# Odd groups' logits on ScalarE, and the eighth tile normalised by ScalarE between the halves of its step

## Chip, cores and metric

The kernel runs on one core of a Trainium2 chip. The metric is the time of one execution on the device in microseconds; runs are told by their median. Everything is float32.

## What is computed

The input x is one image of 512 x 512 positions with 128 channels. A triangle-like mixing layer is followed by a mixture of 64 experts with eight tokens each per image row; only what matters is shown.

```python
def conv(xn):                       # xn = layer norm of x over the channels, eps 1e-6
    a = sigmoid((xn @ Wa1 + ba1) * (xn @ Wa2 + ba2))        # 16 channels
    b = sigmoid((xn @ Wb1 + bb1) * (xn @ Wb2 + bb2))
    g = sigmoid(xn @ Wg + bg)                               # 128 channels, the gate
    z = einsum('bikc,bkjc->bijc', a, b)
    return g * (layernorm(z) @ Wz + bz)
x = x + conv(layernorm(x))
t = tokens(x)                                               # 512*512 tokens
logits = layernorm(t) @ gate_w.T + gate_b                   # 64 experts
probs = softmax(logits, over all tokens)
vals, idx = top_k(probs, 8)                                 # per expert
# gather, pool, two expert matmuls with gelu between, scatter_add into t
```

## The kernel before

The image is cut into 256 groups of eight tiles; a tile is 128 positions by 128 channels. Five engines run a program each (`sync`, `gpsimd`, `scalar`, `vector`, `tensor`), and semaphores written out by hand set the order. All instructions of an engine run in the order of its program, so an instruction that waits holds all behind it. Software pipelining is by lag: in step n an engine works on group n, on n-1, and so on.

**First pass** (`phase1`, `body1`). SyncE loads x of group n into one of eight buffers `x_in`. VectorE takes the statistics of the eight tiles (line 853) and, for two groups at a time, the chain `norm_op` that makes scale and bias (`norm1`, `norm_ready`). GpSimd normalises tiles 0 to 6 in place (line 523; `xn_low` after tile 3, `xn_high` after tile 6); tile 7 is VectorE's own (line 897, `xn_own`), three steps behind its statistics. TensorE does in step n two halves: in each it transposes four tiles of group n (line 1304) and, interleaved, projects four tiles of group n-1 (line 1307). Before half 1 it waits for `xn_high` and `xn_own` of group n; before either half for ScalarE's copy `xT1` of the same half of the group before (`xt_ready`) and the copy `proj` of the one before that (`p1_ready`). ScalarE does per half, in this order: the gate's sigmoid (line 661) and the copy of the projections (line 665), both of group n-1 and after `proj_ready` of this half, then the copy `xT1` of the transposes of group n (line 670). At the end of its step it takes the sigmoid of a's and b's product (line 678), after VectorE's product (line 848). In steps 4 to 11 of each 16 TensorE also transposes two channels of a (line 1322) after half 1.

The waits of TensorE that the text speaks of are lines 1293 to 1297:

```python
for half in range(2):
    if loads:
        pe.wait_ge(xn_low if half == 0 else xn_high, n + 1)
        if half == 1:
            pe.wait_ge(xn_own, n + 1)
```

**Second pass** (`phase2`, `body2`), eight steps a round. VectorE multiplies h by the gate in two halves (lines 997, 1005; `gated_low`, `gated`), GpSimd adds x (lines 589, 591; `y_ready`), VectorE takes the statistics of y (line 1032) and a chain for its root per two groups (`chain2`, `yroot`). TensorE transposes y (line 1371), ScalarE copies it (line 721, `yT`), TensorE makes the logits (line 1378), VectorE multiplies them by the root (line 1026, `logit`), TensorE transposes them (line 1407), VectorE takes the eight largest and their places (lines 1013, 1017), ScalarE the exponential (line 730). Beside it TensorE makes z for the next slab (line 1336), which VectorE takes (`take_z`), and h (line 1349). `h_psum` is one step ahead of VectorE.

**Tail.** The best eight per expert are found, their rows fetched by indirect DMA (line 622), normalised, pooled, sent through the expert (lines 1440, 1456; `weight1` loaded during the last slab, `weight2` in the tail), and written back. Comparisons of token numbers (line 1211, matrices `same`) find rows that were chosen twice. Line 625 and 626 clear `pooled1` and `hidden4`.

Of the kernel before, what the change touches and what calls it, by code (L numbers as in the profile page):

```python
# [9 lines left out]
ALU = mybir.AluOpType  # L10
# [42 lines left out]
def build(nc, x, Wa1, ba1, Wa2, ba2, Wb1, bb1, Wb2, bb2, ln2_g, ln2_b, Wg, bg, Wz, bz,  # L53
# [32 lines left out]
    with ctx:  # L86
# [187 lines left out]
        gated = sem("gated")  # L274
        y_ready = sem("y_ready")
# [220 lines left out]
        def _(pool):  # L496
# [84 lines left out]
            def body2(r, h, rr):  # L581
                for u in range(U2):
                    n = r * U2 + u
                    if valid(n):
# [4 lines left out]
                        G.tensor_tensor(yg[:, s, 0:HT], yg[:, s, 0:HT], xg[:, s, 0:HT], ALU.add)  # L589
# [23 lines left out]

            pool.wait_ge(cell_ready, 1)
# [10 lines left out]
            G.memset(pooled1, 0.0).then_inc(cleared, 1)  # L625
            G.memset(hidden4, 0.0).then_inc(cleared, 1)
# [9 lines left out]
        def _(act):  # L636
# [8 lines left out]


            def body1(r):
                for u in range(U1):
# [22 lines left out]
                    m, v = n - 2, (u - 2) % U1  # L671
                    if valid(m):
                        act.wait_ge(prod_ready, m + 1)
                        rm = chunk_of(r, u, 2)
# [82 lines left out]
        def _(dve):  # L757
# [70 lines left out]
            def body1(r):  # L828
                for u in range(U1):
# [64 lines left out]
                    m, v = n - 3, u - 3  # L894
                    if valid(m):
                        dve.wait_ge(norm_ready, (r * (U1 // 2) + v // 2) + 1)
                        V.tensor_scalar(x_in[:, v % NX1, GT - 1], x_in[:, v % NX1, GT - 1],
                                        norm1[:, v // 2 % 2, 0, v % 2 * GT + GT - 1:v % 2 * GT + GT],
                                        norm1[:, v // 2 % 2, 1, v % 2 * GT + GT - 1:v % 2 * GT + GT],
                                        ALU.mult, ALU.add).then_inc(xn_own, 1)  # L900
# [54 lines left out]
            def root2_op(i, par, base):  # L955
# [10 lines left out]
            def body2(r, h, rr):  # L966
                for u in range(U2):
# [7 lines left out]
                    def chain(*ops):  # L975
                        if chains:
                            for i in ops:
                                root2_op(i, cpar, cbase)
# [40 lines left out]
                    if valid(k):  # L1019
# [16 lines left out]
                    if bn:  # L1036
                        dve.wait_ge(y_ready, n + 1)
# [20 lines left out]
                    if u == 3:  # L1058
                        finish(9)
                    stats(4)  # L1060
# [142 lines left out]
            for k in range(K // 2):  # L1203
                V.tensor_scalar(diag[:, k], ident[:, :], got[:, 0, k:k + 1], None, ALU.mult)
            V.drain().then_inc(diag_ready, 1)
            dve.wait_ge(tok_row_psum, 1)
            V.tensor_copy(tok_row, psum[:, 0, :].rearrange("p (k q) -> p k q", q=P))
            V.drain()
            for s in range(K // 2):
                for t in range(K // 2):  # L1210
                    V.tensor_scalar(same[:, s, t], tok_row[:, t], got[:, 0, s:s + 1], None, ALU.is_equal)  # L1211
            V.drain()
            for t in range(K // 2):
                V.tensor_tensor(same_before[:, t], same[:, t, t], before, ALU.mult)
            V.drain().then_inc(same_ready, 1)

# [18 lines left out]
            dve.wait_ge(count_psum, 1)  # L1235
            V.tensor_scalar(tok_wf, psum[:, 5, 0:K // 2], 1.0, float(2 * N * N), ALU.min, ALU.mult)
            V.drain()
            V.tensor_tensor(tok_wf, tok_wf, got[:, 0], ALU.add)
            V.drain()
            V.tensor_copy(tok_w, tok_wf)  # L1240
# [18 lines left out]
            V.drain().then_inc(ht_ready, 1)  # L1259
            dve.wait_ge(o_psum, 1)  # L1260
# [12 lines left out]
        def _(pe):  # L1273
# [219 lines left out]
```

## Time and profile before

| | |
|---|---|
| median of 3 runs | 2919.0 us (2917.62 to 2920.76) |
| the profiled execution | 2909.0 us, span 2907.3 us |
| TensorE matmul, weight load | 2459.2, 2059.6 us busy |
| VectorE | 2511.9 us |
| ScalarE | 1338.0 us |
| GpSimd | 1836.7 us |
| granted TensorE clock | 0.95 of full on the mean |
| indirect fetch, issue to landing | 2.3 us (median of eight) |

PE is TensorE's matmuls, PEld its weight loads, DVE VectorE, ACT ScalarE, POOL GpSimd, SPq the DMA issues of SyncE. The share of busy time is a mean over passes with different limits, so the windows by pass tell more than the totals. Ends of matmuls are modelled. A row of windows gives the stretch in us from the span's start, its length, the busy time of PE, PEld, DVE, ACT and POOL with the number of instructions in parentheses, the granted clock as a share of full speed, the DMA share and GB/s.

### The profile page before, as it was taken

How to read it: one execution, taken by the hardware profiler on the slowest of the kernel's cores; microseconds unless marked ns; L12 is line 12 of the kernel's file. 1: busy time of each engine (PE TensorE's matmuls, PEld its weight loads, DVE VectorE, ACT ScalarE, POOL GpSimd, SP SyncE). 2: the span in 40 equal slices, each digit the busy share in tenths (PEclk: the TensorE clock that was granted, in tenths of full speed). 3: DMA queues.
4: the chain of work that ended last, by engine and by line, in shares of the span. 5: the costliest groups of instructions: out<-in, count | busy, mean ns of one | idle time of the engine just before them, and what ended most of it. 6: DMA issues, size and time to landing. Idle time of an engine off the chain costs nothing. (4 is left out here: it accounts for less than half of the span.)

```text
span 2907.3 us, 73777 instructions
## 1 busy us (share of the span) xinstructions
PE 2459.2 (85%) x16595; PEld 2059.6 (71%) x16595; DVE 2511.9 (86%) x9891; ACT 1338.0 (46%) x3008; POOL 1836.7 (63%) x2714
## 2 busy tenths in 40 slices
PE   5999999999999977888888888888888888877716
PEld 4888888888888865776767766666767777666514
DVE  6999999999999952999899998899999999999950
ACT  3877777777777751333333333333333333333300
POOL 5988888888888854665566655555556656555420
PEclk9999999999999988999999999999999999899957
DMA  5988888888888854887778877778878878799806
GB/s 169 286 278 279 275 276 276 274 279 277 274 280 278 276 205 132 292 291 264 271 272 271 283 269 253 256 262 275 276 262 282 283 267 283 253 328 335 301 25 236
DMA packets 276382, 763.57 MB, mean 263 GB/s; under 512 B 45594, under 2 KB 78812, under 8 KB 275932
## 3 DMA queue, kind: packets, MB, share of 16 engines
q1 hardware_dynamic: 246988, 740.20, 75.8%
q10 hardware_dynamic: 28560, 19.35, 2.3%
q8 instruction: 104, 1.70, 0.2%
q14 instruction: 218, 1.79, 0.2%
q0 software_dynamic: 512, 0.53, 0.1%
HBM read 472.00 MB, written 287.97 MB: 261 GB/s over the span
## 5 line engine op out<-in xcount | busy, mean ns | idle before, releaser
L523 POOL TENSOR_SCALAR arena<-arena 128x128 f32<-128x128 f32 x1792 | 859.7, 493 | 198.1 <-DVE arena L826 198.1
L1307 PE MATMUL psum<-w_all,arena 128*128 128x192 f32 x4096 | 910.2, 328 | 0.1
L589 POOL TENSOR_TENSOR arena<-arena 128x512 f32<-128x512 f32 x256 | 326.1, 1274 | 614.3 <-DVE arena L997 405.9
L721 ACT ACTIVATE arena<-psum 128x1024 f32<-128x1024 f32 x256 | 262.0, 1023 | 856.2 <-PE psum L1378 846.5
L1307 PEld LDWEIGHTS psum<-w_all,arena 128*128 128x128 f32 x4096 | 627.8, 194 | 39.2 <-ACT arena L670 0.4
L1304 PE MATMUL psum<-ident,arena 128*128 128x128 f32 x2048 | 566.8, 277 | 80.3 <-ACT arena L670 57.7
L1032 DVE BATCH_NORM_STATS2 arena<-arena 128x6 f32<-128x128 f32 x2048 | 504.4, 282 | 31.8 <-POOL arena L591 27.6
L853 DVE BATCH_NORM_STATS2 arena<-arena 128x6 f32<-128x128 f32 x2048 | 506.5, 279 | 0.4 <-issue 0.3
L1378 PE MATMUL psum<-w_exp,arena 128*128 128x64 f32 x4096 | 501.1, 277 | 0.0
L1378 PEld LDWEIGHTS psum<-w_exp,arena 128*128 128x128 f32 x4096 | 495.0, 198 | 0.0
L1304 PEld LDWEIGHTS psum<-ident,arena 128*128 128x128 f32 x2048 | 288.6, 141 | 132.3 <-issue 122.0
L1349 PE MATMUL psum<-arena 64*128 64x512 f32 x1024 | 299.3, 662 | 69.9 <-DVE arena L1005 68.2
L591 POOL TENSOR_TENSOR arena<-arena 128x512 f32<-128x512 f32 x256 | 323.6, 1264 | 7.0 <-DVE arena L1005 7.0
L670 ACT ACTIVATE arena<-psum 128x512 f32<-128x512 f32 x512 | 311.3, 608 | 10.2 <-PE psum L1304 10.2
L661 ACT ACTIVATE arena<-psum 128x512 f32<-128x512 f32 x512 | 302.9, 592 | 18.0 <-PE psum L1307 10.2
L1407 PEld LDWEIGHTS psum<-ident,arena 128*128 128x128 f32 x1024 | 123.0, 148 | 253.3 <-DVE arena L1026 218.2
L1407 PE MATMUL psum<-ident,arena 128*128 128x128 f32 x1024 | 168.8, 291 | 158.0 <-ACT psum L730 158.0
L1336 PEld LDWEIGHTS psum<-b_flat,arena 128*128 128x128 f32 x1024 | 190.8, 196 | 144.3 <-issue 113.0
L1336 PE MATMUL psum<-b_flat,arena 128*128 (+1 forms) x1024 | 263.7, 403 | 29.9 <-DMA arena<-aT_dram 23.8
L1371 PE MATMUL psum<-ident,arena 128*128 128x128 f32 x2048 | 285.0, 285 | 0.7 <-POOL arena L591 0.6
L1371 PEld LDWEIGHTS psum<-ident,arena 128*128 128x128 f32 x2048 | 248.8, 149 | 3.8 <-issue 2.5
L678 ACT ACTIVATE b_flat<-arena 128x256 f32 (+1 forms) x256 | 106.9, 418 | 243.7 <-DVE arena L848 243.3
(186 smaller groups left out, 3273.9 us busy)
## 6 DMA issues: line engine op xcount, KB each, us to landing
arena<-in_x_dram SPq DMA_DIRECT2D x512, 512.0 KB, 5.0
gate_dram<-arena SPq DMA_DIRECT2D x256, 512.0 KB, 5.3
arena<-gate_dram SPq DMA_DIRECT2D x256, 512.0 KB, 5.8
out_dram<-arena SPq DMA_DIRECT2D x256, 512.0 KB, 3.2
arena<-aT_dram SPq DMA_DIRECT2D x128, 256.0 KB, 5.3
aT_dram<-arena SPq DMA_DIRECT2D x64, 256.0 KB, 2.6
b_flat<-in_L_ffn_weight_dram ACTq DMA_DIRECT2D x64, 256.0 KB, 5.5
b_flat<-in_L_ffn_weight_dram SPq DMA_DIRECT2D x32, 512.0 KB, 11.0
```

The costliest lines, as they stand in the source:

```text
L523: norm = G.tensor_scalar(x_in[:, s, t], x_in[:, s, t], norm1[:, par, 0, i + t:i + t + 1], norm1[:, par, 1, i + t:i + t + 1], ALU.mult, ALU ...
L589: G.tensor_tensor(yg[:, s, 0:HT], yg[:, s, 0:HT], xg[:, s, 0:HT], ALU.add)
L591: G.tensor_tensor(yg[:, s, HT:GT], yg[:, s, HT:GT], xg[:, s, HT:GT], ALU.add).then_inc(y_ready, 1)
L661: A.activation(g_out[:, v % 4, half * HT:(half + 1) * HT].rearrange("p (b t) c -> p b t c", b=2), banks[:, :, :, 4 * C:], ACT.Sigmoid).the ...
L670: A.activation(xT1[:, half], psum[:, half, :], ACT.Copy, bias=1.0).then_inc(xt_ready, 1)
L853: last = V.bn_stats(st1[:, u // 2 % 2, u % 2 * GT + t], x_in[:, u % NX1, t])
L1032: last = V.bn_stats(st2[:, u // 2 % 2, u % 2 * GT + t], yg[:, u % NX, t])
L1304: xt = PE.transpose(psum[:, half, t * P:(t + 1) * P], x_in[:, u % NX1, half * HT + t], ident[:, :])
L1307: pr = PE.matmul(psum[:, 2 + 2 * half + t // 2, at:at + 4 * C + CZ], xT1[:, half, t * P:(t + 1) * P], w_all[:, :], start=True, stop=True)
L1336: last = PE.matmul(psum[:, bank, 0:SLAB], at_in[:, slot, k], ba_all[:, k, c, z_cols(slab)], start=(k == 0), stop=(k == KB - 1))
L1371: last = PE.transpose(psum[:, 2 + t // HT, t % HT * P:(t % HT + 1) * P], yg[:, v % NX, t], ident[:, :])
L1378: last = PE.matmul(psum[:, 4 + v % 2, t * E:(t + 1) * E], yT[:, t * P:(t + 1) * P], w_exp[:, :], start=True, stop=True)
```

## The change

In the first pass tile 7 of group n is normalised by ScalarE, in its step n after the copy `xT1` of half 0, by an activation Identity with scale and bias per partition; VectorE's instruction goes. ScalarE's sigmoid of a and b lags three groups instead of two. In the second pass, of the odd groups ScalarE makes `logit` with eight activations, ahead of its copy `yT`; VectorE keeps the even ones, and its chain waits for `logit_ready` before it overwrites the root. GpSimd signals the first half of y (`y_low`), and VectorE's statistics and TensorE's transposes begin on it. TensorE's transposes of the logits move from the end of a step to behind the transposes of y in the next. In the tail the memsets move ahead, and the comparisons of token numbers behind the expert's hidden layer.

```diff
@@ gpsimd, second pass
-G.tensor_tensor(yg[:, s, 0:HT], yg[:, s, 0:HT], xg[:, s, 0:HT], ALU.add)
+G.tensor_tensor(yg[:, s, 0:HT], yg[:, s, 0:HT], xg[:, s, 0:HT], ALU.add).then_inc(y_low, 1)
@@ gpsimd, tail
+            G.memset(hidden4, 0.0).then_inc(cleared, 1)
+            for v in range(NX):
+                pool.wait_ge(y_stored[v], NG // NX * 16)
+            G.memset(pooled1, 0.0).then_inc(cleared, 1)
             pool.wait_ge(cell_ready, 1)
...
-            G.memset(pooled1, 0.0).then_inc(cleared, 1)
-            G.memset(hidden4, 0.0).then_inc(cleared, 1)
@@ scalar, first pass
+            def normalise(v, pairs):
+                act.wait_ge(norm_ready, pairs)
+                act.sem_inc(act_gate, 1)
+                at = v % 2 * GT + GT - 1
+                A.activation(x_in[:, v % NX1, GT - 1], x_in[:, v % NX1, GT - 1], ACT.Identity,
+                             scale=norm1[:, v // 2 % 2, 0, at:at + 1], bias=norm1[:, v // 2 % 2, 1, at:at + 1]).then_inc(xn_own, 1)
...
                             A.activation(xT1[:, half], psum[:, half, :], ACT.Copy, bias=1.0).then_inc(xt_ready, 1)
+                            if half == 0:
+                                normalise(u, r * (U1 // 2) + u // 2 + 1)
-                    m, v = n - 2, (u - 2) % U1
+                    m, v = n - 3, (u - 3) % U1
@@ scalar, second pass, ahead of the copy yT
+                    k, w = n - 3, (u - 3) % U2
+                    if u % 2 == 0 and valid(k):
+                        act.wait_ge(l_psum, k + 1)
+                        act.wait_ge(lt_psum, k)
+                        act.sem_inc(act_gate, 1)
+                        act.wait_ge(chain2, (r * (U2 // 2) + (u - 3) // 2 + 1) * CH2)
+                        act.sem_inc(act_gate, 1)
+                        for t in range(GT):
+                            at = w % 2 * GT + t
+                            last = A.activation(logit[:, t], psum[:, 4 + w % 2, t * E:(t + 1) * E], ACT.Copy,
+                                                scale=yroot[:, w // 2 % 2, at:at + 1])
+                        last.then_inc(logit_ready, 1)
@@ vector, first pass
-                    m, v = n - 3, u - 3
-                    if valid(m):
-                        dve.wait_ge(norm_ready, (r * (U1 // 2) + v // 2) + 1)
-                        V.tensor_scalar(x_in[:, v % NX1, GT - 1], x_in[:, v % NX1, GT - 1],
...
-                                        ALU.mult, ALU.add).then_inc(xn_own, 1)
@@ vector, second pass
+                if i == 5:
+                    since(dve, logit_ready, groups)
+                    dve.sem_inc(dve_gate, 1)
...
-                    if valid(k):
+                    if u % 2 == 1 and valid(k):
                         dve.wait_ge(l_psum, k + 1)
...
-                        dve.wait_ge(y_ready, n + 1)
+                        dve.wait_ge(y_low, n + 1)
...
+                    if bn:
+                        dve.wait_ge(y_ready, n + 1)
                     stats(4)
@@ tensor, second pass
-                        pe.wait_ge(y_ready, m + 1)
+                        pe.wait_ge(y_low, m + 1)
                         since(pe, yt_ready, m)
                         for t in range(GT):
+                            if t == HT:
+                                pe.wait_ge(y_ready, m + 1)
...
+                    m = n - 4
+                    if valid(m):
+                        pe.wait_ge(logit_ready, m + 1)
+                        since(pe, exp_done, m)
...
-                    m = n - 3
-                    if valid(m):
-                        pe.wait_ge(logit_ready, m + 1)
-                        since(pe, exp_done, m)
```

## Rows read from the trace of the kernel before

**Rows 1.** Windows: each engine's busy time in a stretch, clock, DMA share, GB/s.

```profile
200.00:600.00 400.00, 369.66 (x2461) 333.82 (x2460) 374.44 (x1697) 293.30 (x690) 329.93 (x689) 1.00 0.87 277
...
1400.00:2000.00 600.00, 522.94 (x3473) 420.15 (x3471) 548.55 (x1957) 206.36 (x441) 348.25 (x327) 0.95 0.79 268
...
2600.00:2750.00 150.00, 115.06 (x809) 91.33 (x808) 135.87 (x498) 49.43 (x105) 71.45 (x59) 0.95 0.93 338
...
2750.00:2907.00 157.00, 64.57 (x781) 47.67 (x780) 51.99 (x159) 9.85 (x22) 27.82 (x25) 0.64 0.36 127
```

**Rows 2.** Groups of lines, 200 to 1000 us: busy, mean ns, idle before, releaser.

```profile
L678 ACT ACTIVATE b_flat<-arena 128x256 f32 x198 | 82.6, 417 | 207.3 <-DVE arena L848 207.3
...
L897 DVE TENSOR_SCALAR arena<-arena 128x128 f32<-128x128 f32 x198 | 77.1, 389 | 0.0
```

**Rows 3.** Instructions in order of time, start and duration, 28 to 52 us.

```profile
44.59 0.60 ACT L670 ACTIVATE arena<-psum 128x512 f32<-128x512 f32 x1
...
45.29 0.30 PE L1304 MATMUL psum<-ident,arena 128*128 128x128 f32 x1 [0.31 <-ACT arena L670]
...
47.06 0.27 PE L1304 MATMUL psum<-ident,arena 128*128 128x128 f32 x1
...
47.35 0.60 ACT L661 ACTIVATE arena<-psum 128x512 f32<-128x512 f32 x1 [0.90 <-PE psum L1307]
...
48.10 0.60 ACT L670 ACTIVATE arena<-psum 128x512 f32<-128x512 f32 x1
...
49.01 0.60 ACT L661 ACTIVATE arena<-psum 128x512 f32<-128x512 f32 x1 [0.30 <-PE psum L1307]
```

**Rows 4.** The same view, ScalarE alone, 300 to 330 us.

```profile
302.92 0.60 ACT L670 ACTIVATE arena<-psum 128x512 f32<-128x512 f32 x1
...
303.48 0.60 ACT L661 ACTIVATE arena<-psum 128x512 f32<-128x512 f32 x1
```

**Rows 5.** View of line 661: count, duration min/median/max, first and last start.

```profile
L661 ACT ACTIVATE arena<-psum x512: 576/597/620, 43.8 to 1067.3; 128x512 f32<-128x512 f32 x171
```

**Rows 6.** Groups of ScalarE's lines by shape, whole span.

```profile
L670 ACT ACTIVATE arena<-psum 128x512 f32<-128x512 f32 x512 | 311.3, 608 | 10.2 <-PE psum L1304 10.2
...
L730 ACT ACTIVATE psum<-psum,arena 128x512 f32<-128x512 f32 x256 | 169.5, 662 | 99.7 <-DVE arena L1017 79.8 <-ACT arena L726 2.0
...
L696 ACT ACTIVATE arena<-b_flat 128x256 f32<-128x256 f32 x48 | 19.8, 412 | 84.8 <-DVE b_flat L925 70.5 <-issue 14.3
```

**Rows 7.** Groups of lines, 1300 to 2500 us.

```profile
L1032 DVE BATCH_NORM_STATS2 arena<-arena 128x6 f32<-128x128 f32 x1512 | 373.0, 282 | 17.6 <-POOL arena L591 16.7 <-issue 0.9
```

**Rows 8.** Instructions in order of time, 1788 to 1803 us, VectorE.

```profile
1793.42 0.67 DVE L1026 TENSOR_TENSOR arena<-psum,arena 128x512 f32<-128x512 f32 x1
...
1794.01 1.64 DVE L1032 BATCH_NORM_STATS2 arena<-arena 128x6 f32<-128x128 f32 x8
```

**Rows 9.** Windows around two gaps of TensorE in the second pass.

```profile
1218.00:1220.00 2.00, 0.62 (x5) 0.38 (x4) 2.00 (x7) 0.83 (x3) 2.00 (x2) 1.00 0.15 59
...
1220.00:1222.00 2.00, 2.00 (x21) 2.00 (x19) 2.00 (x8) 0.42 (x1) 1.82 (x3) 1.00 1.01 302
...
1793.00:1795.00 2.00, 0.62 (x6) 0.42 (x4) 2.00 (x8) 0.78 (x2) 2.00 (x2) 1.00 0.17 68
...
1795.00:1797.00 2.00, 2.00 (x12) 1.88 (x10) 0.64 (x4) 0.42 (x1) 1.26 (x2) 0.51 0.86 290
```

**Rows 10.** Instructions in order of time in the tail, 2752 to 2908 us.

```profile
2780.97 0.18 DVE L1117 CAST arena<-arena 128x16 f32<-128x16 int32 x1 [8.58 <-DMA arena<-cand_dram]
...
2813.44 12.38 DVE L1211 TENSOR_SCALAR arena<-arena 128x128 f32<-128x128 f32 x16
...
2813.50 0.94 POOL L622 DMA_INDIRECT arena<-out_dram,arena  x1 [0.30 <-issue]
...
2816.19 6.94 POOL L626 MEMSET b_flat<- 128x8192 f32 x1
...
2826.92 0.87 DVE L1219 BATCH_NORM_STATS2 arena<-arena 128x6 f32<-128x128 f32 x4
```

More of the change, by code:

```diff
@@ L274, in build @@
         gated = sem("gated")
+        y_low = sem("y_low")
         y_ready = sem("y_ready")
@@ L953, in _, with root2_op @@
                 take_z(zi, 1, zi % C, 7 - zi % 2)
-            def root2_op(i, par, base):
+            def root2_op(i, par, base, groups=0):
                 st = st2[:, par]
@@ L977, in chain @@
                             for i in ops:
-                                root2_op(i, cpar, cbase)
+                                root2_op(i, cpar, cbase, 2 * p - 2)
                     def chain_last():
@@ L1201, in _ @@
             V.drain().then_inc(tok_ready, 1)
[L1203 to L1215, printed above, removed]
             dve.wait_ge(rows_in, 16 * K // 2)
@@ L1233, in _ @@
             V.drain().then_inc(pooled_ready, 1)
[L1235 to L1240, printed above, removed]
             dve.wait_ge(h1_done, EC)
@@ L1259, in _ @@
             V.drain().then_inc(ht_ready, 1)
+            for k in range(K // 2):
+                V.tensor_scalar(diag[:, k], ident[:, :], got[:, 0, k:k + 1], None, ALU.mult)
+            V.drain().then_inc(diag_ready, 1)
+            dve.wait_ge(tok_row_psum, 1)
+            V.tensor_copy(tok_row, psum[:, 0, :].rearrange("p (k q) -> p k q", q=P))
+            V.drain()
+            for s in range(K // 2):
+                for t in range(K // 2):
+                    V.tensor_scalar(same[:, s, t], tok_row[:, t], got[:, 0, s:s + 1], None, ALU.is_equal)
+            V.drain()
+            for t in range(K // 2):
+                V.tensor_tensor(same_before[:, t], same[:, t, t], before, ALU.mult)
+            V.drain().then_inc(same_ready, 1)
+            dve.wait_ge(count_psum, 1)
+            V.tensor_scalar(tok_wf, psum[:, 5, 0:K // 2], 1.0, float(2 * N * N), ALU.min, ALU.mult)
+            V.drain()
+            V.tensor_tensor(tok_wf, tok_wf, got[:, 0], ALU.add)
+            V.drain()
+            V.tensor_copy(tok_w, tok_wf)
             dve.wait_ge(o_psum, 1)
@@ L1401, in body2 @@
                         turn_zn(7)
-                    m = n - 3
-                    if valid(m):
-                        pe.wait_ge(logit_ready, m + 1)
-                        since(pe, exp_done, m)
-                        for g in range(HT):
-                            last = PE.transpose(psum[:, 6, g * P:(g + 1) * P],
-                                                logit[:, 2 * g:2 * g + 2, :].rearrange("p t e -> p (t e)"), ident[:, :])
-                        last.then_inc(lt_psum, 1)
             phase2(pe, body2)
@@ L1414, in _ @@
             pe.sem_inc(ends, 1)
-            pe.wait_ge(diag_ready, 1)
-            pe.wait_ge(tail_pool, 5)
-            for k in range(K // 2):
-                last = PE.matmul(psum[:, 0, k * P:(k + 1) * P], ones_m, diag[:, k], start=True, stop=True)
-            last.then_inc(tok_row_psum, 1)
-            pe.wait_ge(same_ready, 1)
-            for t in range(K // 2):
-                for s in range(t + 1):
-                    last = PE.matmul(psum[:, 5, t:t + 1], same[:, s, t] if s < t else same_before[:, t],
-                                     ones_m[:, 0:1], start=(s == 0), stop=(s == t))
-            last.then_inc(count_psum, 1)
             pe.wait_ge(rows_ready, 1)
@@ L1447, in _ @@
             last.then_inc(ht_psum, 1)
+            pe.wait_ge(diag_ready, 1)
+            pe.wait_ge(tail_pool, 5)
+            for k in range(K // 2):
+                last = PE.matmul(psum[:, 0, k * P:(k + 1) * P], ones_m, diag[:, k], start=True, stop=True)
+            last.then_inc(tok_row_psum, 1)
+            pe.wait_ge(same_ready, 1)
+            for t in range(K // 2):
+                for s in range(t + 1):
+                    last = PE.matmul(psum[:, 5, t:t + 1], same[:, s, t] if s < t else same_before[:, t],
+                                     ones_m[:, 0:1], start=(s == 0), stop=(s == t))
+            last.then_inc(count_psum, 1)
             pe.wait_ge(ht_ready, 1)
```

8 lines of the change are left out of this document (5 added, 3 removed).

## The prediction

> **What bounds the kernel now.** I read the windows first [rows 1]. The kernel has a first pass (to about 1067 us), a stretch without much work, a second pass (about 1160 to 2755) and a tail. In the first pass three engines are nearly full: in 400 us TensorE is busy 370, VectorE 374, GpSimd 330, and the DMA share is 0.87. ScalarE has 293. So anything that lengthens TensorE's or VectorE's round there costs in full. In the second pass VectorE leads (549 of 600 us), TensorE follows (523), ScalarE has 206. In the last slice of that pass the DMA share is 0.93. ScalarE's sigmoid at line 661 runs twice a group, 512 times from 43.8 to 1067.3 us [rows 5], so one step (one group of eight tiles) takes (1067.3 - 43.8) / 255.5 = 4.01 us in the first pass. In the second pass the statistics at line 1032 run eight per group, 1512 in a window of 1200 us [rows 7]: 189 groups, 6.35 us a step.
>
> Then I read the order of one step of the first pass in time [rows 3]. TensorE's work is two halves of four transposes and four projections each. A half that followed a wait took 45.29 to 47.06, 1.77 us, before the next began. Two halves are 3.5 of the 4.01 us. The next half can begin without waiting for ScalarE's work on the one just finished: it needs only what ScalarE did for the half before. That is the overlap on which the 4.01 us rest.
>
> **The eighth tile in the first pass.** This is the large term. Before, VectorE normalises tile 7 of group n at its own step n+3, 256 times 0.39 us [rows 2]. Now ScalarE does it for group n in its step n, after the copy of the transposes of half 0 of that same group. TensorE's lines are untouched: before half 1 of step n it waits for `xn_own` to reach n+1. So half 1 of step n now waits for ScalarE's normalise of group n, which stands in ScalarE's queue behind `xT1` of half 0 of group n, which waits for TensorE's half 0 of group n, and behind the gate sigmoid and the copy of `proj`, which wait for the projections of the same half. Nothing of that overlaps with TensorE any more. From rows the round is:
> - from the first transpose of a half to ScalarE's sigmoid on it: 47.06 to 49.01, 1.95 us [rows 3];
> - sigmoid to the start of the copy at line 670: 47.35 to 48.10, 0.75 us [rows 3];
> - start of that copy to the start of the next queued instruction: 302.92 to 303.48, 0.56 us [rows 4];
> - the normalise, 128x128 from SBUF, is not in the trace. A 128x256 from SBUF takes 412 ns and a 128x512 608 ns, 0.77 ns an element, so 128 elements give 314 ns. Its scale and bias are both read per partition: the exponential at 128x512 with one such operand takes 662 ns against 608, so two add 108 [rows 6]. I take 0.42 us; the bounds are 0.2 (all but latency overlapped) and 0.66 (the 512-wide one);
> - result to TensorE: the copy that starts at 44.59 ends at 45.19, TensorE starts at 45.29, 0.10 us [rows 3];
> - half 1, after which half 0 of the next step can follow at once, since its tiles and its copies are long ready: 1.77 us.
>
> Sum 5.55 us. In 8 of 16 steps two further transposes follow half 1; at about 0.11 us each (an estimate: a transpose with its projection has 0.44 us, 1.77 over four, and I give the transpose a quarter of it) they add 0.22, so 0.11 us on the mean: **5.66 us a step instead of 4.01, +1.65 us, times 256 = +422 us**. With the bounds of the normalise it is +366 and +484.
>
> What speaks for relief: VectorE loses 0.39 us a step, and the activation at line 678 now lags three groups instead of two, which takes away the wait for VectorE's product (207 us in 800) [rows 2]. Neither is worth anything once TensorE and ScalarE follow each other: VectorE, at 374 / 100 - 0.39 = 3.35 us a step, and GpSimd, at 3.3, then wait for x's buffers. ScalarE's own work is 2.94 us a step plus 0.42 (293 us in 400 are 100 steps [rows 1]); after half 1 it has until the end of the next half 0 for three activations and line 678, which just fits.
>
> **ScalarE's price by the book.** The Trainium skill (ScalarE: Activation LUTs, What ACT_TABLE_LOAD costs) gives a base of 186 ns, 0.833 ns an element and 93 ns for each pointer operand: 479 ns here, which would make the term +437. The same page (Table sets: the hidden batching unit) says that cheap functions, identity among them, are in every set, so no table load comes with the new function; no row shows Identity.
>
> **Odd groups' logits, second pass.** VectorE's multiply of 128x512 (line 1026) goes for half of the groups: it starts at 1793.42 and what follows at 1794.01, 0.59 us [rows 8]. 128 times 0.59 = -75 us, if VectorE stays the bound. In its place ScalarE runs eight 128x64 activations, each with a scale per partition. By the slope above one is 412 - 192 x 0.77 + 54 = 0.32 us [rows 6], started 0.25 us apart about 2.0 us (bounds 1.0 and 2.6). ScalarE has two thirds of its time free [rows 1]; queued behind the block is the copy of `yT`, which by the code has to wait for TensorE's logit matmuls of the group before anyway, and these stand behind the transposes that release the block; so I cost it at nothing. If that cover is gone it costs up to 2 us in every second step, +256 us at worst, but VectorE waits for `h_psum`, a step ahead. VectorE's idle time from GpSimd's second add (17 us in 1200 [rows 7], so some 23 in the pass) goes with `y_low`: VectorE and TensorE start on the first half of y 1.3 us earlier. The logit transposes come later in TensorE's queue and no longer stall it for the exponential. Against that, TensorE has 523 of 600 us and becomes the next bound, and in the last 150 us the DMA share is 0.93 [rows 1], so the last 32 groups (200 us) give back 16 x 0.59 = 9 us. I take **-75 us** for the pass, from -110 to -20.
>
> **The tail.** The statistics of the fetched rows start at 2826.92 though the last fetch was issued at 2813.50 and takes 0.94 us and, like the indirect fetches of places, some 2.3 to land: moving the comparisons behind brings them 10 us forward [rows 10]. The memset of `hidden4`, 6.94 us on GpSimd (2816.19), now stands at about 2776.3 with that of `pooled1` behind it, to 2785, and VectorE begins at 2780.97 [rows 10]; its work beside that memset crawls in this trace (16 comparisons of 128x128 took 12.38 us at line 1211, with the memsets beside them for most of it), so up to 4 us come back. The moved comparisons have the loads of `weight2` as cover. Net **-6 us** (-11 to +6).
>
> **Sum.** +422 - 75 - 6 = +341. The profiled execution took 2909.0 us (span 2907.3), the runs' median is 2919.0, 0.3% more. On its own time that is 2909 + 341 = 3250; the runs are told by their median, so I give 2919 + 341 = **3260 us**.
>
> **Rivals.**
> A, the clock falls. TensorE would idle 3.78 - 1.77 = 2.0 us in each 5.66. Rows show both [rows 9]: with 0.62 us of work in 2 us the clock stayed full in the next stretch at 1220, and fell to half at 1795. In both cases the work around the gap was thin; here 3.5 dense us stand between gaps. If it fell for the pass, each half takes twice 1.77 and a step 9.2 us: (9.2 - 4.01) x 256 = +1330, about 4170 us with the rest; in part of the steps, 3400 to 3700. The Trainium skill (TensorE: Matmul & The Clock Gate, HAM oscillation) warns that bursts with waits between them can leave every burst at the slow clock. Chance 0.07.
> B, faster: the wait is hidden. TensorE idles 0.5 us a step already; if the normalise were done before half 0 ends, the pass stays at 4.01 and the total is 2919 - 81 = 2838 us. It decides itself at a stall below 0.5 us a step, against 2.0 from rows; it needs me to have the order of ScalarE's queue wrong. Chance 0.05.
> C, ScalarE becomes the bound: line 678 and the normalise push the sigmoid of the next half 0 back by 0.5 us or more, or the logit block delays `yT`: +100 to +250 more, 3350 to 3500 us. Chance 0.08.
> D, the forecast, 0.80.
>
> **Numbers.** The range holds D with the bounds of the normalise (-56, +62), of the second pass (-35, +55) and a little of C: 3160 to 3350 us. A measurement of this kernel can tell about 0.2% from no change. Faster 0.05 (B), same 0.01, slower 0.94.
>
> **What the profile after would show.** Line 661's first to last over 255.5 gives 5.5 to 5.8 us (rivals: 4.0, or 9). TensorE's idle before line 1304 is released by the new activation, about 2.0 us 256 times; VectorE and GpSimd in the first pass fall to two thirds. TensorE's clock is 1.00 there. In the second pass line 1026 is x128, and a step is 6.05 us. The statistics of the tail's rows start some 6 us earlier after the pass's end. I would be wrong if the wait of half 1 is not seen.

## The result and the profile after

The changed kernel takes 3608.8 us (median of 4 runs, 3605.4 to 3612.2) against 2918.3 beside it: a ratio of 1.2365, interval 1.2344 to 1.2386. The forecast was 3260 us with a range of 3160 to 3350. The direction is right, the size is not: half of the loss wasn't foreseen. The profiled execution took 3612.2 us, its span is 3610.5, 703.2 more than the 2907.3 of before.

The page of the changed kernel: the granted clock in 40 slices, the DMA queue that carries instructions, and three of the costliest groups (line 524 is GpSimd's normalise, 1327 TensorE's transposes, 672 the gate's sigmoid; before 523, 1304, 661).

```profile
PEclk8888888888888888888879999999999999999967
...
q14 instruction: 267, 2.19, 0.2%
...
L524 POOL TENSOR_SCALAR arena<-arena 128x128 f32<-128x128 f32 x1792 | 809.3, 475 | 1007.6 <-DVE arena L851 1007.6
...
L1327 PE MATMUL psum<-ident,arena 128*128 128x128 f32 x2048 | 649.3, 318 | 591.3 <-issue 281.7
...
L672 ACT ACTIVATE arena<-psum 128x512 f32<-128x512 f32 x512 | 305.9, 597 | 907.1 <-PE psum L1330 854.2
```

Its windows, columns as in [rows 1]:

```profile
200.00:600.00 400.00, 271.34 (x1417) 238.59 (x1415) 189.24 (x927) 195.20 (x455) 180.41 (x399) 0.84 0.53 161
600.00:1000.00 400.00, 269.68 (x1429) 237.62 (x1430) 187.21 (x918) 196.89 (x457) 179.16 (x399) 0.85 0.52 159
...
2100.00:2700.00 600.00, 541.67 (x3626) 427.53 (x3626) 560.33 (x1997) 295.70 (x853) 362.58 (x338) 0.98 0.83 280
```

Views of three of its lines, as in [rows 5]: the gate's sigmoid, ScalarE's new normalise, and VectorE's first gate product of the second pass (line 997 before):

```profile
L672 ACT ACTIVATE arena<-psum x512: 597/597/609, 42.8 to 1838.0; 128x512 f32<-128x512 f32 x171
...
L655 ACT ACTIVATE arena<-arena x256: 482/502/505, 37.1 to 1832.4; 128x128 f32<-128x128 f32 x128
...
L1018 DVE TENSOR_TENSOR arena<-psum,arena x256: 667/680/693, 1923.0 to 3466.3; 128x512 f32<-128x512 f32 x128
```

The gate product of before, for the second pass:

```profile
L997 DVE TENSOR_TENSOR arena<-psum,arena x256: 666/683/693, 1149.2 to 2750.2; 128x512 f32<-128x512 f32 x128
```

Read against [rows 1]: in 400 us of the first pass VectorE now does 927 instructions, of before some 1700, TensorE 1417 of 2461 and ScalarE, which has one more a step, 455 of 690; and TensorE's clock is 0.84 where it was 1.00. TensorE's busy time falls less than its work, because work at half clock takes longer. No engine is full any more. The stages, each from the first to the last start of a line (first pass: the gate's sigmoid; second pass: the first gate product; tail: from its last start to the span's end):

| us | before | after | difference | forecast |
|---|---|---|---|---|
| up to the first pass | 43.8 | 42.8 | -1.0 | 0 |
| first pass | 1023.5 | 1795.2 | +771.7 | +422 |
| between the passes | 81.9 | 85.0 | +3.1 | 0 |
| second pass | 1601.0 | 1543.3 | -57.7 | -75 |
| tail | 157.1 | 144.2 | -12.9 | -6 |
| span | 2907.3 | 3610.5 | +703.2 | +341 |

A step of the first pass took 4.01 us and takes 1795.2 / 255.5 = 7.03; 5.66 was forecast. The whole miss stands in that stage. Three steps in order of time, PE and ACT only, most rows left out (line 681 is the copy `xT1`):

```profile
900.28 0.30 PE L1327 MATMUL psum<-ident,arena 128*128 128x128 f32 x1 [2.12 <-issue]
...
903.69 0.60 ACT L672 ACTIVATE arena<-psum 128x512 f32<-128x512 f32 x1 [3.51 <-PE psum L1330]
...
907.83 0.30 PE L1327 MATMUL psum<-ident,arena 128*128 128x128 f32 x1 [1.98 <-issue]
...
909.61 0.27 PE L1327 MATMUL psum<-ident,arena 128*128 128x128 f32 x1
...
909.81 0.60 ACT L672 ACTIVATE arena<-psum 128x512 f32<-128x512 f32 x1 [2.07 <-PE psum L1330]
...
911.73 0.60 ACT L672 ACTIVATE arena<-psum 128x512 f32<-128x512 f32 x1 [0.26 <-PE psum L1330]
...
912.72 0.59 ACT L681 ACTIVATE arena<-psum 128x512 f32<-128x512 f32 x1
913.19 0.49 ACT L655 ACTIVATE arena<-arena 128x128 f32<-128x128 f32 x1
913.79 0.30 PE L1327 MATMUL psum<-ident,arena 128*128 128x128 f32 x1 [2.27 <-ACT arena L655]
...
917.06 0.60 ACT L672 ACTIVATE arena<-psum 128x512 f32<-128x512 f32 x1 [3.37 <-PE psum L1330]
...
921.12 0.30 PE L1327 MATMUL psum<-ident,arena 128*128 128x128 f32 x1 [1.98 <-issue]
```

Half 1 begins at 900.28, 907.83, 913.79 and 921.12. Each time TensorE had stood for about 2 us, and each time it starts 0.1 us after the normalise ends: the chain that the prediction laid out is there. The profile puts only 81 of these waits down to line 655 and most of the others under "issue"; it is the 0.1 us behind the normalise's end that names the releaser there. But only the step from 907.83 takes 5.96 us; its neighbours take 7.55 and 7.33. The windows of the same stretch say why:

```profile
900.00:902.00 2.00, 1.72 (x8) 1.56 (x9) 0.00 (x0) 0.18 (x1) 1.68 (x4) 0.65 0.72 293
902.00:904.00 2.00, 2.00 (x9) 1.81 (x9) 0.58 (x4) 0.31 (x1) 0.00 (x0) 0.50 0.01 4
...
908.00:910.00 2.00, 2.00 (x15) 1.92 (x15) 1.46 (x6) 0.19 (x1) 1.11 (x3) 1.00 0.22 75
...
912.00:914.00 2.00, 0.21 (x2) 0.24 (x3) 1.27 (x7) 1.57 (x4) 2.00 (x5) 1.00 0.97 311
914.00:916.00 2.00, 2.00 (x10) 1.80 (x10) 1.69 (x11) 0.00 (x0) 1.28 (x3) 0.56 0.45 180
916.00:918.00 2.00, 2.00 (x10) 1.82 (x9) 0.09 (x1) 0.94 (x3) 0.00 (x0) 0.59 0.08 8
```

After the gap at 912 the clock falls to its lower level (1.2 GHz) for most of the next burst, and the half that began at 913.79 needs 3.3 us until the sigmoid at 917.06, against 2.0 at full clock (907.83 to 909.81). After the gap before 907.83 it stays at 2.4 GHz. A mean of 0.85 over 400 us is half clock in (1 - 0.85) / 0.5 = 30% of the time.

A second thing turns up once in 16 steps, that is once a round of ScalarE's loop (the loop has 14 rounds, so it jumps back 13 times; the first two and the last two rounds are written out). PE and ACT again, around one such place:

```profile
364.51 0.43 ACT L691 ACTIVATE b_flat<-arena 128x256 f32 x1
...
365.27 0.49 PE L1330 MATMUL psum<-w_all,arena 128*128 128x192 f32 x2
...
369.74 0.60 ACT L672 ACTIVATE arena<-psum 128x512 f32<-128x512 f32 x1 [4.80 <-issue]
...
372.39 0.45 PE L1327 MATMUL psum<-ident,arena 128*128 128x128 f32 x1 [6.63 <-issue]
```

ScalarE has done the last instruction of its round (line 691), the projections for the next sigmoid are ready at 365.8 (the last matmul starts at 365.27 and takes 0.49), and the sigmoid starts at 369.74. "Issue" says that the engine waited for nothing that the profile shows. In the trace of before ScalarE's next instruction follows 0.2 us after the jump; here it takes 4.4 to 5.3 us, at all 13 jumps.

### The profile page after: what moved, and what is told of

It reads as the page before. It is cut to its first block and busy times, and to the rows that moved or that the text cites. A ratio compares the mean times of both kernels' runs of the same rounds, so it can differ in the third digit from the quotient of the medians.

```text
span 3610.5 us, 75220 instructions
## 1 busy us (share of the span) xinstructions
PE 2711.1 (75%) x16595; PEld 2242.5 (62%) x16595; DVE 2350.0 (65%) x9507; ACT 1663.3 (46%) x4288; POOL 1787.0 (49%) x2714
## 5 line engine op out<-in xcount | busy, mean ns | idle before, releaser
L524 POOL TENSOR_SCALAR arena<-arena 128x128 f32<-128x128 f32 x1792 | 809.3, 475 | 1007.6 <-DVE arena L851 1007.6
L1330 PE MATMUL psum<-w_all,arena 128*128 128x192 f32 x4096 | 1145.5, 383 | 0.1
L1327 PE MATMUL psum<-ident,arena 128*128 128x128 f32 x2048 | 649.3, 318 | 591.3 <-issue 281.7
L1330 PEld LDWEIGHTS psum<-w_all,arena 128*128 128x128 f32 x4096 | 767.0, 233 | 71.3 <-ACT arena L681 0.4
L1327 PEld LDWEIGHTS psum<-ident,arena 128*128 128x128 f32 x2048 | 338.9, 166 | 659.7 <-issue 481.7
L873 DVE TENSOR_TENSOR arena<-arena 128x256 f32<-128x256 f32 x256 | 168.5, 658 | 731.9 <-issue 438.6
L1411 PEld LDWEIGHTS psum<-w_exp,arena 128*128 128x128 f32 x4096 | 487.4, 195 | 0.0
L1396 PE MATMUL psum<-ident,arena 128*128 128x128 f32 x2048 | 296.2, 285 | 33.3 <-ACT arena L746 18.0
L1396 PEld LDWEIGHTS psum<-ident,arena 128*128 128x128 f32 x2048 | 238.9, 145 | 131.3 <-POOL arena L590 39.0
L739 ACT ACTIVATE arena<-psum,arena 128x64 f32<-128x64 f32 x1024 | 223.7, 329 | 70.2 <-PE psum L1403 26.5
L755 ACT ACTIVATE psum<-psum,arena 128x512 f32<-128x512 f32 x256 | 169.5, 662 | 124.9 <-DVE arena L1038 114.1
```

The costliest lines, as they stand in the source:

```text
L524: norm = G.tensor_scalar(x_in[:, s, t], x_in[:, s, t], norm1[:, par, 0, i + t:i + t + 1], norm1[:, par, 1, i + t:i + t + 1], ALU.mult, ALU ...
L1327: xt = PE.transpose(psum[:, half, t * P:(t + 1) * P], x_in[:, u % NX1, half * HT + t], ident[:, :])
L1330: pr = PE.matmul(psum[:, 2 + 2 * half + t // 2, at:at + 4 * C + CZ], xT1[:, half, t * P:(t + 1) * P], w_all[:, :], start=True, stop=True)
L1396: last = PE.transpose(psum[:, 2 + t // HT, t % HT * P:(t % HT + 1) * P], yg[:, v % NX, t], ident[:, :])
L1411: last = PE.matmul(psum[:, 4 + v % 2, t * E:(t + 1) * E], yT[:, t * P:(t + 1) * P], w_exp[:, :], start=True, stop=True)
```

## Experiments

The theories for the first pass. **Order**: half 1 waits for ScalarE's normalise, at full clock 5.7 to 6 us a step. **Clock**: the gaps of about 2 us bring TensorE to half clock in part of the steps. **Jump**: ScalarE stands for about 4.5 us after its loop's jump back, and the loop's added code is the reason. The rivals are that the longer lag of line 691 or an edit of the second pass is to blame, and that ScalarE's added work itself is the bound. All ratios are to the kernel before, on the same chip.

**1. The tile alone, undone and done.** The first has the changed kernel with tile 7 back on VectorE:

```diff
@@ scalar
                             A.activation(xT1[:, half], psum[:, half, :], ACT.Copy, bias=1.0).then_inc(xt_ready, 1)
-                            if half == 0:
-                                normalise(u, r * (U1 // 2) + u // 2 + 1)
@@ vector
                         chain(11)
+                    m, v = n - 3, u - 3
+                    if valid(m):
+                        dve.wait_ge(norm_ready, (r * (U1 // 2) + v // 2) + 1)
+                        V.tensor_scalar(x_in[:, v % NX1, GT - 1], x_in[:, v % NX1, GT - 1],
...
+                                        ALU.mult, ALU.add).then_inc(xn_own, 1)
```

> The changed kernel with the eighth tile of the first pass back on VectorE, all else as changed (ScalarE's sigmoid lagging three groups, odd logits on ScalarE, tail). Theory 1, the tile's place in ScalarE's queue is the whole loss: the first pass returns to 1023 us or a little less, the second stays 58 us below the kernel before and the tail 13 below, so about 2918 - 58 - 13 + 3 = 2850 us. Rival, part of the loss comes from the longer lag of the sigmoid or from the rest of the change: over 2920 us.

Measured: 2861.8 us, ratio 0.9808 (0.9785 to 0.983). The line view of the sigmoid:

```profile
L672 ACT ACTIVATE arena<-psum x512: 597/598/617, 43.7 to 1074.0; 128x512 f32<-128x512 f32 x171
```

The first pass takes 1030.3 us, 4.03 a step, with the clock at 1.00 in 200 to 1000 us. The second run is the reverse: the kernel before with the tile's move and nothing else (the mirror image of the diff above, with line 678's lag left at two).

> The kernel before with the eighth tile alone moved to ScalarE between the halves; the sigmoid keeps its lag of two. Theory 1: the whole loss is there, 2918 + 772 = 3690 us, and no less with the shorter lag, since VectorE's product is long done. Rival, the lag of three carries a part: then this one is below 3640 us.

Measured: 3719.9 us, ratio 1.2738 (1.2703 to 1.2773); first pass 1824.7 us. So the tile's move alone costs all of it, 801 us in the first pass, and the rest of the change is a gain. The lag of three isn't to blame: without it the step is longer still (7.14 us, at a clock of 0.82 to 0.83).

**2. The clock, by filling TensorE's gap.** Seven more matmuls of 128 columns (ident by ident, into a bank that ScalarE has just emptied, read by nobody) stand ahead of the waits of half 1; views count two records for each, as for a projection:

```diff
                     for half in range(2):
+                        if loads and half == 1:
+                            since(pe, xt_ready, 2 * m + half + 1)
+                            for _ in range(7):
+                                PE.matmul(psum[:, 1, 0:P], ident[:, :], ident[:, :], start=True, stop=True)
```

> The changed kernel, with seven idle matmuls of 128 columns ahead of TensorE's wait for the eighth tile, in every step of the first pass; they take about 1.8 us of the 2.0 us in which TensorE waits, and their results are overwritten. Theory 2, the order gives 5.9 us a step and the rest of the 7.03 us is the half clock that TensorE falls to after the gap: with the gap filled the granted clock of the first pass is 1.00, a step 5.9 to 6.2 us, and the total 3610 - 230 = 3380 us, though TensorE executes more. Rival, the clock costs nothing because the round is bound elsewhere: total 3610 us or more at whatever clock.

Measured: 3424.8 us, ratio 1.1733 (1.1702 to 1.1764): 184 us faster than the changed kernel, with more work. Its window, columns as before:

```profile
200.00:600.00 400.00, 351.49 (x2498) 330.00 (x2497) 212.09 (x1029) 220.63 (x513) 203.46 (x448) 0.97 0.58 180
```

The clock is 0.97 instead of 0.84, the first pass 1606.2 us instead of 1795.2: the order is the same, so 189 us were the clock's. This shows the cause: the idle gap, not the waiting, lowers the clock. It falls short of the 3380 us and the clock of 1.00 that were expected; the pauses at the jumps are still there (4.3 to 4.5 us each).

**3. The jump, by writing the loop out.** ScalarE's first pass has no loop any more; its instructions and their order are the same:

```diff
-            phase1(act, body1)
+            for r in range(NCHUNK + 2):
+                body1(r)
```

> The changed kernel with ScalarE's program of the first pass written out for all rounds in place of a loop; instructions and their order are the same. In the changed kernel ScalarE stands still for some 4 us once per 16 steps with nothing to wait for, when its loop goes back. Theory 3, the jump back in a loop body that has grown costs this: the 14 pauses go, the step falls from 7.03 by 4.4 / 16 = 0.28 us and somewhat more with the clock, total 3610 - 70 = 3540 us (3510 to 3560). Rival, the pause has another cause (a transfer, a semaphore): total stays at 3610 us with the pauses.

Measured: 3563.3 us, ratio 1.2211 (1.2191 to 1.2232), first pass 1742.3 us, 52.9 less, 4.1 for each of the 13 jumps. The clock is 0.85 as before. The waits of the changed kernel from 200 to 1500 us (total, times, longest) hold a line that the written-out one has no counterpart of:

```profile
ACT arena L672 <- issue: 45.1, 11, 4.8
```

**4. Both at once**, the fill and the written-out loop.

> The changed kernel with both: seven idle matmuls ahead of TensorE's wait for the eighth tile, and ScalarE's first pass written out without a loop. Theories 1 to 3 together: what is left is the order alone, at the full clock and without pauses. A full-clock step of the changed kernel takes 5.9 us by its rows, 1.9 more than before; so the first pass is 5.9 to 6.05 us a step, 1510 to 1545 us, the total 3330 to 3365 us. If the three do not add up (a fourth term), the total is over 3400 us.

Measured: 3334.4 us, ratio 1.1447 (1.1429 to 1.1464). Line view of the sigmoid, and a step in order of time (line 1321 is the fill, 1332 the transposes):

```profile
L672 ACT ACTIVATE arena<-psum x512: 597/597/608, 43.3 to 1563.5; 128x512 f32<-128x512 f32 x171
```

```profile
900.25 1.72 PE L1321 MATMUL psum<-ident 128*128 128x128 f32 x14
900.57 0.60 ACT L672 ACTIVATE arena<-psum 128x512 f32<-128x512 f32 x1 [0.20 <-PE psum L1335]
901.16 0.38 ACT L676 ACTIVATE arena<-psum 128x256 f32<-128x256 f32 x1
901.44 0.59 ACT L681 ACTIVATE arena<-psum 128x512 f32<-128x512 f32 x1
901.92 0.49 ACT L655 ACTIVATE arena<-arena 128x128 f32<-128x128 f32 x1
902.51 0.30 PE L1332 MATMUL psum<-ident,arena 128*128 128x128 f32 x1 [0.54 <-issue]
```

The fill ends at 901.97 and TensorE still waits 0.54 us for the normalise, so it delays nothing. The pass takes 1520.2 us with the clock at 0.99 to 1.00 and no pause: this is the order alone, 5.95 us a step. The whole +772 us of the first pass then divides into 1520.2 - 1023.5 = **+497 for the order**, 1742.3 - 1520.2 = **+222 for the clock** and 1795.2 - 1742.3 = **+53 for the jumps**. By the other way, through the filled kernel with its loop, it is 497, 189 and 86, so the split between clock and jumps depends on which is taken out first. That the filled kernel has a clock of 0.97 with the jumps and 0.99 to 1.00 without them suggests that part of the 86 is half clock behind the pauses.

**5. The place of the normalise.** It stands at the head of ScalarE's step instead of behind the copy of half 0, so half 1 doesn't wait for half 0's own chain:

```diff
                     n = r * U1 + u
+                    if valid(n):
+                        normalise(u, r * (U1 // 2) + u // 2 + 1)
...
-                            if half == 0:
-                                normalise(u, r * (U1 // 2) + u // 2 + 1)
```

> The changed kernel, with ScalarE's normalise of the same tile of the same group moved from behind the copy of half 0 to the head of the step, before it waits for half 0. Nothing else differs and ScalarE does as much. Theory 1, only the place counts: TensorE's half 1 finds the tile ready, the first pass is 1023 us or less (VectorE has 0.39 us a step less), total 2780 to 2850 us, granted clock 1.00. Rival, ScalarE's added load is the cause: the total stays above 3200 us.

Measured: 2956.9 us, ratio 1.013 (1.0108 to 1.0153), first pass 1135.3 us. One move of one instruction gives back 652 us, so neither the work of the normalise nor its engine is the fault, but where it stands. It falls short of the 2780 to 2850 us that were expected: the pauses at the 13 jumps are there again (3.8 to 4.7 us from the branch to the next instruction), and the clock is 0.97. The same with ScalarE's first pass written out:

> ScalarE's normalise at the head of the step, as in the run that had it there, and ScalarE's first pass written out without a loop. Theory 3: that run's first pass of 1135 us was longer than the 1023 us before only through 14 pauses of some 4 us and the half clock (61 us) behind them; without them it is 980 to 1030 us, the total 2800 to 2850 us. Rival, the normalise at the head holds ScalarE up by itself: total stays above 2930 us.

Measured: 2882.9 us, ratio 0.9876 (0.9858 to 0.9893), first pass 1065.6 us: the pauses, with the half clock behind them, were worth 69.7 us here, 5.4 for each of 13 jumps. The pass is still above the 980 to 1030 us that were expected, 35 us over the kernel with the tile on VectorE (1030.3). TensorE's waits for line 655, from 200 to 1000 us (total, times, longest):

```profile
PE psum L1328 <- ACT arena L655: 26.8, 64, 0.4
```

So on ScalarE this instruction has a price even in the better of the two places that were tried.

**6. What makes a jump slow.** The kernel of the first experiment has 300 instruction records of ScalarE in a round, as before, and no pause (0.2 us from the branch to the next instruction); the changed kernel has 340. Three increments of a semaphore that no one waits on, added to each of 16 steps, make 348:

```diff
                     n = r * U1 + u
+                    if valid(n):
+                        for _ in range(3):
+                            act.sem_inc(act_gate, 1)
```

> The run with the eighth tile back on VectorE (2862 us, no pause in its first pass), with three semaphore increments more per step in ScalarE's loop of the first pass, as many instructions as the normalise adds, and nothing that waits on them. Theory 3, the size of the loop body decides: 14 pauses of some 4 us appear, the first pass grows by 30 to 110 us. Rival, the pauses come from the activation itself: no pause, the total stays at 2862 to 2875 us.

Measured: 2856.7 us, ratio 0.9796 (0.9779 to 0.9812), first pass 1026.8 us: no pause, where 30 to 110 us more were expected. This spoke against the code's size, so it was tried with eight in place of three (428 records):

> The run with three extra semaphore increments a step in ScalarE's loop had 348 records of instructions in a round and no pause at the jump back, while the changed kernel has 340 and pauses of some 4 us. Here it is eight extra increments a step, some 428 records. If the size of the loop body decides at all, pauses appear now and the total is 2880 to 2960 us; rival, size never does it: no pause, 2852 to 2865 us.

Measured: 2919.7 us, ratio 1.0029 (1.0015 to 1.0044), first pass 1091.4 us. Its line of the waits from 200 to 1500 us:

```profile
ACT arena L675 <- issue: 59.2, 13, 4.8
```

The pauses are there, 64.6 us over the run with three, 5.0 a jump, from instructions that do nothing else. So added instructions cause them by themselves, without the normalise. And the other way round, the changed kernel with 16 records fewer a round (324):

```diff
                 act.wait_ge(norm_ready, pairs)
-                act.sem_inc(act_gate, 1)
```

> The changed kernel without the semaphore increment that stands before the normalise, 16 instructions fewer in a round (324 records of 340); the order of the work is the same. If the size decides, with its bound between, the pauses may go and the total falls to some 3550 us as with the loop written out; if 324 is still too long, the pauses stay and the total is 3600 us.

Measured: 3613.2 us, ratio 1.2408 (1.2385 to 1.2431): the pauses stay, as this row in order of time shows:

```profile
370.24 0.60 ACT L671 ACTIVATE arena<-psum 128x512 f32<-128x512 f32 x1 [4.54 <-issue]
```

348 records without a pause and 324 with one can't follow from the count alone. The page's line of the instruction queue goes with the pauses: 218 packets before, 213, 214 and 222 in the kernels without a pause (tile undone, padded by three, written out), 267 in the changed and the trimmed one, 281 when padded by eight. The Trainium skill (Runtime: NRT & Kernel Launch, Instruction fetch mechanics) says that most engines hold 512 instructions in two blocks of 256 and that a taken branch to a target outside them makes the engine wait for a fetch. Worked out from that (an estimate, which takes a record of the trace for an instruction), a loop of more than 256 and less than 512 instructions is safe or not by where it lies against the blocks, which would suit 348 and 324. No run here moved a loop without changing it, so this part stays open.

**7. The second pass.** The kernel of experiment 5 with all logits on VectorE again (ScalarE's block out, VectorE's `u % 2 == 1` out):

> The run with the normalise at the head of the step (2957 us, second pass 1549 us), with all logits on VectorE again; the signal of y's first half, the new place of the logit transposes and the tail stay. Theory 4, as predicted: VectorE is the bound of the second pass and the multiply is what it gains, so the pass grows by 128 x 0.59 less the last groups, 60 to 70 us, to about 1612 us, and the total to 3020 us. Rival, the gain of 58 us came from the first half's signal and TensorE's new order: the pass grows by under 25 us.

Measured: 3005.9 us, ratio 1.0303 (1.028 to 1.0326). The first pass is the same (1137.4), the second takes 1591.4 us against 1549.0: ScalarE's logits give 42.4 us, where 60 to 70 were expected by the theory and under 25 by its rival. The other edits would give the other 1601.0 - 1591.4 = 9.6, but that is hardly clear of the scatter: kernels with the same second pass differ by up to some 16 us from one profile to another (1541.3 to 1557.1; the pass of before took 1601.0 and, in experiment 1's second run, 1608.4).

**8. A better version.** The changed kernel with the first pass of before (tile 7 on VectorE, and line 678's lag two again), second pass and tail as changed:

```diff
-                    m, v = n - 3, (u - 3) % U1
+                    m, v = n - 2, (u - 2) % U1
...
-                        rm = chunk_of(r, u, 3)
+                        rm = chunk_of(r, u, 2)
```

> The run with the eighth tile back on VectorE (first pass 1030 us), with ScalarE's sigmoid of a and b lagging two groups again as before, so that only the second pass and the tail are changed. If the lag of three has cost the 7 us by which that run's first pass is longer than before, it returns to 1023 us and the total is 2855 us; rival, the lag of three helps, as ScalarE no longer waits for VectorE's product: total 2870 us or more.

Measured: 2854.7 us, ratio 0.979 (0.9775 to 0.9805): faster than both kernels, by about 2% against the one before. Its first pass is 1028.0 us against 1030.3 with the lag of three, so the lag makes no difference that can be told; the intervals of the two overlap. The 1023 us that a return to the lag of two was expected to bring didn't come: the pass of before (1023.5) is 3 to 7 us shorter than in all three kernels with the tile on VectorE and no pause (1026.8, 1028.0, 1030.3), and no run tells that from scatter.

## Why the prediction was wrong, point by point

**The bound and the chain** were right. TensorE stands before each half 1 until the normalise ends, VectorE and GpSimd do little more than half of their work per time, and the kernel without the chain is back at 4.03 us. Rival C, ScalarE as the bound, didn't come: with the same work in another order (experiment 5) the pass is 660 us shorter.

**The clock is the step that failed.** The prediction took it as full because "3.5 dense us stand between gaps" and gave a fall, in whole or in part of the steps, 0.07. The rows it had [rows 9] showed one gap after which the clock stayed and one after which it fell; that dense work between the gaps would hold it up was my reading, and no row showed it. "The work around the gap was thin" was a misreading too. The windows of before just ahead of the gap after which the clock fell:

```profile
1789.00:1791.00 2.00, 2.00 (x21) 2.00 (x20) 1.81 (x9) 0.00 (x0) 0.00 (x0) 1.00 1.06 312
1791.00:1793.00 2.00, 1.50 (x9) 0.70 (x8) 1.85 (x6) 1.19 (x2) 1.52 (x2) 1.00 0.84 322
```

TensorE was busy 3.5 of 4 us there, as dense as what was to protect the changed kernel. Rival A's second branch, "in part of the steps, 3400 to 3700", came true on top of the forecast: 189 to 222 us. The Trainium skill's warning (TensorE: Matmul & The Clock Gate, HAM oscillation) that bursts with waits between them can leave every burst at the slow clock held here in part: the mean clock is 0.84 to 0.85, so some bursts stayed fast. The waits of the page's case are longer ones, for DMA; here waits of about 2 us for another engine were enough.

**The jump** wasn't foreseen at all: 53 to 86 us from the jump back of ScalarE's loop. No row of before could show it, since that loop had no pause.

**The order term** was 422 and measured 497. The terms of a step of the filled, written-out kernel (902.51 to 908.29, 5.78 us), of the changed one's full step, and as forecast:

| us | forecast | filled, written out | changed |
|---|---|---|---|
| first transpose of half 0 to the sigmoid | 1.95 | 2.07 | 2.12 |
| sigmoid to the copy | 0.75 | 0.87 | 0.99 |
| copy to the normalise | 0.56 | 0.48 | 0.47 |
| normalise | 0.42 | 0.49 | 0.49 |
| to TensorE | 0.10 | 0.10 | 0.11 |
| half 1 | 1.77 | 1.77 | 1.78 |
| sum | 5.55 | 5.78 | 5.96 |

With the extra transposes and the ends of the pass the mean is 5.95 instead of 5.66. The two mis-sized terms are the first two: each was read from one place early in the pass (28 to 52 us). The normalise is 0.50 on the median, within its bounds. The Trainium skill (ScalarE: Activation LUTs, What ACT_TABLE_LOAD costs) gave 479 ns where the trace has 502. There was no table load for Identity either: the first pass has two loads, at 25.8 and 41.5 us, as before at 26.1 and 42.5.

**The second pass** gives 57.7 instead of 75. VectorE's multiply of logits is gone from half of the groups; groups of lines from 1930 to 3470 us, the columns as in [rows 2], and one block in order of time:

```profile
L1053 DVE BATCH_NORM_STATS2 arena<-arena 128x6 f32<-128x128 f32 x2034 | 499.8, 281 | 7.2 <-POOL arena L590 3.4 <-issue 3.1 <-POOL arena L592 0.7
...
L739 ACT ACTIVATE arena<-psum,arena 128x64 f32<-128x64 f32 x1008 | 220.2, 329 | 67.0 <-PE psum L1403 23.4 <-PE psum L1411 21.8 <-issue 19.8
...
L1047 DVE TENSOR_TENSOR arena<-psum,arena 128x512 f32<-128x512 f32 x127 | 85.2, 671 | 0.0
```

```profile
3461.77 1.75 ACT L739 ACTIVATE arena<-psum,arena 128x64 f32<-128x64 f32 x8 [1.99 <-PE psum L1403]
```

One activation takes 329 ns (320 forecast), the block of eight 1.75 us (2.0), and VectorE's idle time ahead of the statistics (line 1053) is 7.2 us in 1540, against 29.0 in 1595 before, as expected of `y_low`. The failed size is 128 x 0.59 = 75 taken in full: 42.4 came. Why the rest didn't is open: in the windows both VectorE (560 of 600 us) and TensorE (542, at a clock of 0.98) are busier than before (549 and 523), and whether TensorE's work took the rest wasn't tried. The step of 6.05 us that was forecast is what was measured (1543.3 / 255), but by luck: the 6.35 of before came from a part of the pass, and the whole has 1601.0 / 255 = 6.28, so a base and a gain that were both too large cancel.

**The tail** gains 12.9 instead of 6. In order of time:

```profile
3490.43 6.92 POOL L615 MEMSET b_flat<- 128x8192 f32 x1
...
3495.01 4.11 DVE L1140 CAST arena<-arena 128x16 f32<-128x16 int32 x1 [8.41 <-DMA arena<-cand_dram]
...
3533.13 0.87 DVE L1228 BATCH_NORM_STATS2 arena<-arena 128x6 f32<-128x128 f32 x4 [6.53 <-DMA arena<-out_dram,arena]
...
3564.47 3.23 DVE L1271 TENSOR_SCALAR arena<-arena 128x128 f32<-128x128 f32 x16
```

The cast that took 0.18 us [rows 10] takes 4.11 beside the memset, the 4 us that were to come back. The 16 comparisons, now away from the memsets, take 3.23 us instead of 12.38, so the prediction's reading that the memsets slow VectorE was right. From the last first gate product to the statistics it is 3533.1 - 3466.3 = 66.8 us against 76.7 before, where 10 - 4 = 6 was forecast. The two terms were nearly right: from the last fetch (3530.65) to the statistics it is 2.5 us instead of 13.4, 10.9 less, and from the cast to the last fetch 35.6 instead of 32.5, 3.1 more. What the sum left out is 2.1 us less ahead of the cast and 3.0 less behind the statistics; no run shows why.

The sum of the misses: first pass 75 + 222 + 53 = 350, second pass 17, tail -7, between the stages 2: 362 us, the difference of 703 and 341.

## What to carry to other kernels

When a wait is put into the middle of an engine pair's round, cost the chain in series first: place can count for more than the engine or the length of the instruction (a normalise of 0.5 us cost 772 us in one place and 35 to 105 in another, clock and jumps included). If that chain leaves TensorE gaps of some 2 us in each round, don't take the clock as full from one gap that was survived; give the half clock a chance of its own, and try idle matmuls in the gap as the test. And count the instructions that an edit adds to a loop of an engine: look at the first instruction after the loop's jump and at the packets of the instruction queue.

## What the runs showed that was not expected

- A gap of about 2 us (2.0 to 2.4, where no pause lengthens it) in each 6 to 7.5 us lowers TensorE's clock in some steps and not in others, 30% of the time in all. Seven idle matmuls (1.72 us) in it bring the clock to 0.97 and save 184 us of the whole.
- A loop of ScalarE that grew from 300 to 340 records a round pauses at each jump back (4.4 to 5.3 us from the branch to the next instruction, against 0.2); 128 increments of a semaphore a round do the same to a kernel that had no pause (+64.6 us over 13 jumps), 48 don't, and 324 records pause where 348 don't.
- The profile puts these pauses mostly under "issue" on ScalarE, and in the neighbours' rows as waits for whatever came last: they are found by their period, not by their name.
